# Moving the high half of one block of key differences two slots later on ScalarE

## What was changed

In the second unit (unit 1) the high half of the second block of differences stands behind slot 12 in place of slot 10. Jobs on other engines keep their places.

```diff
 DIFF_POOL = ((1, 0), (1, 5), (2, 0), (2, 5))
-DIFF_HI = ((1, 4), (1, 10), (2, 4), (2, 12))
+DIFF_HI = ((1, 4), (1, 12), (2, 4), (2, 12))
 DIFF_LO = ((1, 2), (1, 6), (2, 2), (3, 0))
 DIFF_KEEP = ((1, 8), (2, 0), (2, 8))
```

## The computation

```python
x = x + cross_attention(layernorm(x), ctx)       # 2048 queries x 256, 1601 keys x 192, 16 heads of 64
x = x + experts(layernorm(x))                    # 8 experts, each takes its best 513 tokens, hidden 1024

def cross_attention(x, context):
    q, k, v = x @ Wq, context @ Wk, context @ Wv
    scores = einsum('bqhd,bkhd->bhqk', q, k) / sqrt(64)
    return einsum('bhqk,bkhd->bqhd', softmax(scores), v) @ Wo + bo
```

## Baseline

| | |
|---|---|
| median of 3 runs | 1465.75 us (1463.95 to 1466.49) |
| profiled execution | 1472.21 us, span 1470.5 us |
| mean granted TensorE clock | 0.948 |
| busy: TensorE / VectorE / ScalarE / GpSimd | 90% / 69% / 54% / 62% |
| TensorE busy, 500 to 600 us | 99.12 us of 100, granted clock 1.00 |
| VectorE / ScalarE / GpSimd busy there | 77.43 / 62.38 / 78.06 us |

### Profiler output for the unedited kernel

The page is one execution under the profiler, slowest core; times in us unless marked ns, Lnnn a source line. Parts: engine busy times, 40 slices in busy tenths (PEclk is TensorE's granted clock), DMA queues, the critical chain, the costliest instruction groups (busy, mean ns, idle before and its releaser), DMA issues. The chain is left out here.

```text
span 1470.5 us, 25020 instructions
## 1 busy us (share of the span) xinstructions
PE 1325.5 (90%) x8354; PEld 840.1 (57%) x8354; DVE 1016.6 (69%) x1664; ACT 793.4 (54%) x1069; POOL 913.7 (62%) x465
## 2 busy tenths in 40 slices
PE   4989999999999999999999999999958716998995
PEld 3645555555555555555555555554438606998995
DVE  6567778787787877878777777877537374655552
ACT  2326666665665666666566666666532114555652
POOL 3206886887787688688678768877864003354343
PEclk8889999999999999999999999999978756999998
DMA  8350001001001000100100100011045232454422
GB/s 245 121 183 1 18 21 60 16 16 56 20 23 40 30 16 23 60 16 16 55 23 15 45 31 16 23 49 68 21 142 179 63 111 90 118 133 98 92 35 26
DMA packets 75476, 88.81 MB, mean 60 GB/s; under 512 B 10427, under 2 KB 55516, under 8 KB 75356
## 3 DMA queue, kind: packets, MB, share of 16 engines
q1 hardware_dynamic: 68572, 78.32, 16.2%
q0 software_dynamic: 6784, 8.94, 3.8%
HBM read 58.98 MB, written 27.99 MB: 59 GB/s over the span
## 5 line engine op out<-in xcount | busy, mean ns | idle before, releaser
L800 POOL TENSOR_TENSOR acc_p<-acc_p,x_in 128x1024 f32<-128x1024 f32 x192 | 488.0, 2542 | 129.4 <-ACT x_in L881 123.2
L94 DVE TENSOR_REDUCE mx_part<-ps_m 128x1 f32<-128x512 f32 x558 | 367.2, 686 | 184.7 <-PE ps_m L82 182.8
L881 ACT ACTIVATE x_in<-ps_s 128x1024 f32<-128x1024 f32 x384 | 379.4, 1023 | 101.1 <-PE ps_s L716 75.4
L728 PE MATMUL ps_o<-x_in,v 128*64 128x512 f32 x1664 | 406.2, 606 | 0.0
L705 PE MATMUL ps_s<-q,k 64*128 64x512 f32 x2496 | 383.8, 395 | 0.0
L705 PEld LDWEIGHTS ps_s<-q,k 64*128 64x128 f32 x2496 | 273.8, 185 | 41.7 <-ACT x_in L881 6.5
L82 PE MATMUL ps_m<-k,q 64*128 64x512 f32 x744 | 218.3, 458 | 15.0 <-ACT kept L570 6.2
L728 PEld LDWEIGHTS ps_o<-x_in,v 128*64 128x64 f32 x1664 | 99.5, 136 | 179.7 <-issue 143.6
L82 PEld LDWEIGHTS ps_m<-k,q 64*128 64x128 f32 x744 | 102.2, 185 | 154.0 <-issue 98.1
L800 DVE TENSOR_TENSOR acc_d<-acc_d,x_in 128x1024 f32<-128x1024 f32 x96 | 165.2, 1721 | 11.9 <-ACT x_in L881 11.7
L94 DVE TENSOR_REDUCE mx_part<-kept 128x1 f32<-128x512 f32 x186 | 127.6, 686 | 24.9 <-ACT kept L570 22.8
(11 more groups left out here) (258 smaller groups left out, 2039.9 us busy)
## 6 DMA issues: line engine op xcount, KB each, us to landing
w_in<-in_w SPq DMA_DIRECT2D x16, 1024.0 KB, 5.0
v_st<-rec_scr SPq DMA_DIRECT2D x64, 128.0 KB, 2.9
o_scr<-v_st SPq DMA_DIRECT2D x32, 256.0 KB, 2.1
v_scr<-c_in SPq DMA_DIRECT2D x13, 512.0 KB, 2.6
v<-v_scr SPq DMA_DIRECT2D x8, 832.0 KB, 5.3
ot<-o_scr SPq DMA_DIRECT2D x2, 2048.0 KB, 10.5
x_in<-in_x SPq DMA_DIRECT2D x4, 512.0 KB, 8.5
x<-in_x SPq DMA_DIRECT2D x4, 512.0 KB, 10.2
```

What stands on the lines that cost most here:

```text
L94: dve.tensor_reduce(part[:, j // S.MF, j % S.MF:j % S.MF + 1], bank[:, 0:S.MC], AX.X, ALU.max).then_inc(done or G.rough_used[hd], 1)
L728: last = pe.matmul(ps_o[hd * HP:hd * HP + DH, :], v[b][:, s, hd * DH:(hd + 1) * DH], probs[:, g % RING, hd * QC:(hd + 1) * QC], start=(s = ...
L800: eng.tensor_tensor(acc, other, probs[:, (u * KT + t) % RING, :], ALU.add).then_inc(done, 1)
L881: act.activation(probs[:, g % RING, :], ps_s[:, g % 2, :], ACT.Exp, bias=G.pad_bias[:, 0:1] if s == KT - 1 else 0.0, scale=SCALE).then_inc ...
```

## Measured

Change in run time: -0.48%.

The changed kernel takes 1459.14 us (median of 6 runs, 1457.14 to 1461.23) against 1466.14 us for the kernel before beside it (6 runs). The ratio is 0.9952, with a 95% interval of 0.9939 to 0.9965: 7.0 us, or 0.48%, faster.

A forecast was written before the change was run, and what follows sets the result against it. The prediction took TensorE to bound attention, so the change is worth what it gives back there: 1465.75 - 6.2 (7 x 0.88) = 1459.6 us, taken as 1460.0 us, with a range of 1457.8 to 1464.0.

The forecast's parts named there:

- TensorE sets the pace and was held only by the bank: Attention: TensorE busy 97.8 to 100% of each 100 us at full granted clock; ScalarE, VectorE and GpSimd have slack.
- The copy of the score block is done before TensorE wants its bank: Second unit of each pair: `kept` copy about 1.3 us or more earlier, by about 526.6 us; matmul wants bank at 527.6.
- The cost comes once in each pair: Whole kernel: TensorE's waits on `kept` are 6.2 us in 7 waits, one per pair making a next pair's keys.
- The high half fits into idle time behind slot 12 and GpSimd does not wait for it: Behind slot 12: 0.55 us copy near 529 us falls into ScalarE's idle 1.95 us; GpSimd wants it only at 530.76.
- The way to the other side: GpSimd's low half, join, denominator and tail copy slide about 1 us in 7 pairs: 1470 us; slower by over 0.2%: 0.04.
- Seven times 0.88 us makes 6.2 us: TensorE's wait on `kept` in the second unit: 7 x 0.88 = 6.2 us removed, nothing added on the path.
- ordinary issue time: Part of a modelled matmul gap may be this, so 1460.0 us was taken in place of 1459.6.
- TensorE had no gap behind the wait, so the gain lasts: Behind the `kept` wait TensorE ran without a gap, so the 0.88 us gained per pair should last.

## Looking back

### Why the prediction was right

The main cause of the 7.0 us gained (1466.14 to 1459.14 us) is a wait, not the place of a copy. Behind slot 10 (the eleventh of a unit's 13 key blocks) ScalarE stood idle 2.7 us in each of 7 pairs for GpSimd's difference, and behind this wait stood the copy of a score block that frees a PSUM bank for TensorE, the engine that sets the pace. With the copy left behind slot 10 and made to read columns that were long there, so that only its wait was gone, the kernel took 1462.05 us against 1471.53 us for the kernel before on the same chip (ratio 0.9949; the change itself has 0.9952). With the copy moved and only the wait put back behind slot 10 it took 1468.45 us (ratio 0.9974), so most of the gain was gone.

- **TensorE sets the pace and was held only by the bank.** Right, but for a detail: in the first of the 100 us stretches read for it (100 to 200 us) the granted clock was 0.97 and not full. With the score block copied ahead of the high half, but the exponentials of slots 11 and 12 still behind it and about 1 us later than in the changed kernel, the kernel took 1463.99 us (ratio 0.9951), and 7.36 of the 7.98 us gained in attention were there: the bank was nearly the whole matter.
- **The copy of the score block is done before TensorE wants its bank.** Right. It started 1.49 us behind slot 10's exponential in place of 3.32 us, and TensorE's 7 waits for it, 6.2 us in all, were gone.
- **The cost comes once in each pair.** Right. With the new place in four of the seven pairs, the stretch of attention that holds all seven places became 4.56 us shorter, 4/7 of the 7.98 us that the full change took off it.
- **The high half fits into idle time behind slot 12 and GpSimd does not wait for it.** Right: it ended at 526.46 us and GpSimd came to it at 528.98. The way to the other side, a slower end because the low half, the join and the denominator slide, did not happen; the join, where GpSimd adds VectorE's sum to its own, kept a 1.24 us wait for VectorE.
- **Seven times 0.88 us makes 6.2 us.** The total came out near the measured one, but two terms were missing. The 0.88 us is the idle time in front of one matmul. By the starts, from the last scores to the multiplication by the values, TensorE loses 1.39 us, since without the wait that matmul overlaps with its neighbours. The forecast even took 0.4 us off this gain, as ordinary issue time; it should have raised it.
- **TensorE had no gap behind the wait, so the gain lasts.** Not wholly. 0.29 us of the 1.39 came back in each pair as a new wait of TensorE for VectorE: VectorE's two sums of exponentials at the unit's end moved beside GpSimd's work and took 2.02 and 2.12 us where they had taken 1.58 and 1.21. The net 1.10 us by these rows is close to what the stretch shows, 7.98 / 7 = 1.14 us. The second sum seems to be the one that matters: with the copy moved but the wait left behind slot 10, the sums took 1.95 and 1.21 us and this new wait was absent. No run changed the second sum alone, so that it causes the wait is read from the rows.
- **From 8.0 us in the stretch to 7.0 us in the median.** In the profiled execution of the changed kernel TensorE's granted clock fell to its lower level in the last pair, behind gaps that the kernel before has too, and 1.8 us went there. Whether the change brings that on, and whether the difference between 8.0 and 7.0 us is of this kind, stays open (see the section on the hardware).

### What to carry to other kernels

When an engine that is far from full waits in program order for another, ask what stands behind the wait: here ScalarE, 54% busy, had time to wait, and 1.1 us a pair was lost because a PSUM bank for the busiest engine was freed behind its 2.7 us wait. Moving the waiting job just behind the one that frees the bank gained nearly as much (ratio 0.9951) as moving it two slots on (0.9952), though ScalarE still waited 0.6 us a pair. Size such a wait on the pipelined engine from start to start of the work around it, and look at what the neighbours now run beside.

### What the runs showed of the hardware

VectorE's sum of two 128x1024 operands took 1.21 us while GpSimd was idle, and 2.12 us when it started 0.02 us behind GpSimd's 1.06 us subtraction, which kept its own speed: 0.91 us more, nearly the other's whole time. In the kernel before the order was the other way round. VectorE's sum had started first (530.30), and GpSimd's same subtraction, started at 530.76, took 2.05 us. That sum itself took 1.58 us and not 1.21; its first 0.50 us fell beside the end of this GpSimd operation:

```profile
529.53 1.27 POOL L779 TENSOR_TENSOR v_st<-v_st 128x512 f32<-128x512 f32 x1
```

The same GpSimd operation took 2.27 us in the changed kernel (526.74), where it was recorded as starting during VectorE's sum of 2.02 us (525.86 to 527.88). Over the kernel VectorE's sums with two such operands went from 1721 to 1818 ns on average (96 of them). The page "SBUF — State Buffer" of the Trainium skill, section "SBUF: two separate sides", calls the port pair of the two engines an exclusive lock and "not a bandwidth split", held by whichever starts first, for a VectorE operation with two SBUF inputs beside a GpSimd operation that reads SBUF; these rows agree with it, as each late one grew by about the time that the other still had to run.

TensorE's clock fell in some executions at one place of the last pair. There VectorE splits the output weights (L939, 2.85 us before and 2.83 us after), and TensorE waits for VectorE's maxima. In the kernel before it was idle 1.79 and 1.81 us and kept its clock at 2.4 GHz throughout. In the changed kernel the gaps were 1.79 and 0.90 us, and in between the granted clock was down to 0.50, that is 1.2 GHz. The columns of these stretches are TensorE, its weight loads, VectorE, ScalarE and GpSimd, the granted clock, DMA share and GB/s, first before and then after:

```profile
1006.00:1014.00 8.00, 5.10 (x36) 2.84 (x32) 7.55 (x9) 4.06 (x6) 6.93 (x3) 1.00 0.10 34
1014.00:1022.00 8.00, 7.30 (x43) 3.33 (x45) 6.41 (x10) 3.92 (x5) 5.67 (x3) 1.00 0.09 33
```

```profile
1005.00:1006.00 1.00, 1.00 (x7) 0.55 (x3) 1.00 (x1) 0.37 (x2) 0.30 (x1) 0.50 0.02 8
1006.00:1007.00 1.00, 0.37 (x1) 0.00 (x0) 0.97 (x3) 0.66 (x1) 0.27 (x1) 0.50 0.00 0
...
1010.00:1011.00 1.00, 1.00 (x4) 0.24 (x2) 0.00 (x0) 0.00 (x0) 1.00 (x1) 0.50 0.00 0
1011.00:1012.00 1.00, 1.00 (x7) 0.29 (x5) 0.00 (x0) 0.09 (x1) 1.00 (x1) 0.95 0.00 0
```

Eight matmuls by the values, 1.94 us long at full clock, took 3.25 us in it:

```profile
1008.41 3.25 PE L728 MATMUL ps_o<-x_in,v 128*64 128x512 f32 x8
```

The unit around it, from one such join of the two sums to the next, took 31.92 us before (992.47 to 1024.39) and 33.70 us after (985.06 to 1018.76). It was 31.90 us in the kernel whose copy stays behind slot 10 without its wait, and 33.65 to 34.15 us in the other three (the wait alone put back, the score block copied first, the new place in four pairs of seven). So the fall does not explain the gain, which the traces show ahead of it, and it made that trace of the changed kernel about 1.8 us longer. Whether it belongs to the execution or to the change was not shown: the last pair makes no differences, so its code is the same in all six kernels, but each has one trace, and the clock fell in all four kernels that move the high half, in some pairs or all, away from its place right behind slot 10, and in neither of the two that leave it there. If it comes with the move, the changed kernel gives about 1.8 of its 8.0 us back there.
